# Tokenizer front of a fused model kernel: patch layout on 128 instead of 118 partitions, normalisation ahead of the eviction, window sum as additions

**Trace summary.** The page is one execution under the profiler, slowest core; times in us unless marked ns, Lnnn a source line. Parts: engine busy times, 40 slices in busy tenths (PEclk is TensorE's granted clock), DMA queues, the critical chain, the costliest instruction groups (busy, mean ns, idle before and its releaser), DMA issues. The chain is left out here.

```text
span 874.1 us, 21431 instructions
## 1 busy us (share of the span) xinstructions
PE 667.2 (76%) x8314; PEld 527.4 (60%) x8314; DVE 525.6 (60%) x1182; ACT 391.8 (45%) x926; POOL 295.9 (34%) x382
## 2 busy tenths in 40 slices
PE   0146619974457999999999999999997179999970
PEld 0135407753235777777777777777776158888850
DVE  4001415646345887888888788888774155766525
ACT  0001202221004666676666666666666035555533
POOL 0011702650227233433343334331000356667333
PEclk9767968977567999999999999999998569999995
DMA  2111327003290000000000000000000312222117
GB/s 57 63 73 53 101 87 258 8 1 122 76 317 12 9 14 15 20 14 15 14 20 14 15 15 20 15 14 14 15 20 14 84 55 74 68 93 70 50 60 275
DMA packets 33171, 51.02 MB, mean 58 GB/s; under 512 B 8876, under 2 KB 25644, under 8 KB 32334
## 3 DMA queue, kind: packets, MB, share of 16 engines
q1 hardware_dynamic: 28272, 39.38, 14.1%
q0 software_dynamic: 4800, 10.27, 3.9%
HBM read 36.71 MB, written 18.00 MB: 63 GB/s over the span
## 5 line engine op out<-in xcount | busy, mean ns | idle before, releaser
L1168 DVE TENSOR_REDUCE mx<-psS 82x8 f32<-82x656 f32 x128 | 106.5, 832 | 33.5 <-PE psS L970 33.5
L979 PE MATMUL psP<-ident_all,prob 82*82 82x82 f32 x1024 | 118.0, 238 | 9.1 <-ACT probT L1105 9.1
L1105 ACT ACTIVATE probT<-psP 82x328 f32<-82x328 f32 x256 | 112.7, 440 | 25.2 <-PE psP L979 25.2
L979 PEld LDWEIGHTS psP<-ident_all,prob 82*82 82x82 f32 x1024 | 90.6, 120 | 52.9 <-issue 29.0
L900 POOL TENSOR_TENSOR big<-big,po 128x256 f32<-128x256 f32 x41 | 29.8, 727 | 256.3 <-ACT po L1092 256.3
L1170 DVE TENSOR_TENSOR prob<-psS,mx 82x656 f32<-82x656 f32 x128 | 107.1, 837 | 4.4
L1097 ACT ACTIVATE prob<-prob 82x656 f32<-82x656 f32 x128 | 94.4, 738 | 0.0
L947 PE MATMUL psQ<-hT,wqkv 128*128 128x328 f32 x256 | 85.6, 459 | 0.6 <-ACT hT L1060 0.5
L251 PE MATMUL tk_ps<-cwT,big 118*128 118x256 f32 x180 | 47.5, 428 | 49.3 <-DMA big<-in_patches 48.8
L251 PEld LDWEIGHTS tk_ps<-cwT,big 118*128 118x128 f32 x180 | 38.9, 219 | 58.1 <-DMA big<-in_patches 34.0
L957 PE MATMUL psQ<-wqkv,hT 128*82 128x256 f32 x256 | 66.6, 383 | 0.0
(11 more groups left out here) (215 smaller groups left out, 1283.6 us busy)
## 6 DMA issues: line engine op xcount, KB each, us to landing
out<-big SPq DMA_DIRECT2D x41, 128.0 KB, 1.7
fused_rows<-in_txt SPq DMA_DIRECT2D x1, 4928.0 KB, 23.2
big<-entry_rows SPq DMA_DIRECT2D x6, 512.0 KB, 6.4
big<-in_patches SPq DMA_DIRECT2D x2, 1475.0 KB
big<-fused_rows SPq DMA_DIRECT2D x1, 2176.0 KB, 9.1
ex_w2aT<-in_w2aT SPq DMA_DIRECT2D x1, 2048.0 KB, 12.0
ex_w1b<-in_ff_w_B SPq DMA_DIRECT2D x2, 1024.0 KB, 19.0
out<-big SPq DMA_DIRECT2D x8, 256.0 KB, 4.8
```

What stands on the lines that cost most here:

```text
L979: mm = te.transpose(psP[0:T, s * T:s * T + T], prob[:, b % 2, g, s, :], ident_all[0:T, 0:T])
L1105: act.activation(probT[:, b % 2, g, :, :].rearrange("p s t -> p (s t)"), psP[0:T, 0:4 * T], ACT.Copy).then_inc(S["probT_ready"], 1)
L1168: v.tensor_reduce(mx[:, half, :, :], s4, X, ALU.max).then_inc(S["max_ready"], 1)
```

**Starting point.**

| | us |
|---|---|
| time, median of 3 | 879.19 (878.78 to 879.66) |
| the profiled execution's own time | 875.91 |
| its span | 874.1 |
| TensorE busy, share of the span | 667.2, 76% |
| VectorE busy | 525.6, 60% |
| last instruction of the tokenizer block | 233.4 |
| first attention instruction | 233.9 |

**Task.**

```python
# x (64, 3, 96, 96); C=256, PS=14 (patch), CS=3 (window side), 6x6 patches -> 2x2 windows of 9
pe   = conv(x, conv_w, stride 14)                 # 36 patches an image, 588 -> 256
red  = mean of pe over each 3x3 window            # (64, 4, 256)
win  = pe grouped by window                       # (64, 4, 9, 256)
q    = ln(red) @ la_wq
k, v = split(ln(win) @ la_wkv)                    # nine positions
agg  = softmax(q.k / 16 over the 9) . v
local_out = red + agg @ la_proj_w + la_proj_b
cls_out   = cls + attention(ln(cls) @ ga_wq, ln(local_out) @ ga_wkv) @ ga_proj_w + ga_proj_b
patch_out = local_out @ mod_w + mod_b
h = concat(patch_out, cls_out, txt)               # 82 tokens, then attention and experts
```

**Modification.** Three edits. PCH, the number of partitions that patches and convolution weights lie on, is 128 instead of 118, so the five chunks hold 640 rows of which 52 are zeros, instead of 590 with 2. In both item loops VectorE issues `normalise(n + 2)` before `consume(n)` (but for item 11). The sum of the nine weighted value tiles is three halving additions in place and a fourth with the ninth tile, instead of one reduction over a strided view.

```diff
-PCH = -(-PIX // 5)
+PCH = 128
...
             def window_sum(h):
                 if h == 1:
                     v.wait_ge(S["tail_ps"], 1)
-                chain(v.tensor_reduce(agg[:], kv[:, :, C:2 * C].rearrange("p n c -> p c n"), X, ALU.add))
+                vals = kv[:, :, C:2 * C]
+                chain(v.tensor_tensor(vals[:, 0:4, :], vals[:, 0:4, :], vals[:, 4:8, :], ALU.add))
+                chain(v.tensor_tensor(vals[:, 0:2, :], vals[:, 0:2, :], vals[:, 2:4, :], ALU.add))
+                chain(v.tensor_tensor(vals[:, 0, :], vals[:, 0, :], vals[:, 1, :], ALU.add))
+                chain(v.tensor_tensor(agg[:], vals[:, 0, :], vals[:, 8, :], ALU.add))
                 v.tensor_tensor(agg[:], agg[:], bkv_row[:, C:2 * C], ALU.add).then_inc(S["agg_ready"], 1)
...
             for n in range(10):
-                consume(n)
                 if n + 2 < 10:
                     normalise(n + 2)
+                consume(n)
                 if n >= 3:
                     dots(n - 3)
...
             for n in range(11, 22):
-                consume(n)
                 if n == 11:
+                    consume(n)
                     patch_row(0)
                 if n + 2 < 22:
                     normalise(n + 2)
+                if n > 11:
+                    consume(n)
```

**Forecast.** In the tokenizer TensorE was taken to set the pace only between waits for loads. Savings of 46 + 19 + 4 + 13 + 2 = 84 us, with some of the class branch, gave 793 us, range 780 to 808.

**Outcome.** Faster: a run takes 10.4% less time than it did.

| | before | after |
|---|---|---|
| time, median of 10 each | 879.03 us (875.2 to 882.9) | 786.8 us (785.2 to 793.3) |
| span of the profiled execution | 874.1 | 781.5 |
| tokenizer block (first attention instruction) | 233.9 | 140.4 |
| rest of the program | 640.2 | 641.1 |
| TensorE busy, whole span | 667.2 | 653.0 |

The ratio is 0.8963, 95% interval 0.8936 to 0.899: faster by 92 us. All of it lies in the tokenizer (233.9 - 140.4 = 93.5 us by the two profiles).

The account below looks back on a forecast made before the run.

Parts of the forecast that it names:

- TensorE sets the pace between waits: Tokenizer, the first 233 us: TensorE was taken to set the pace only between waits, and the waits to be for loads.
- Waits for patches: Tokenizer: with patches loaded in about 27 us instead of about 100, some 3 of 48.8 us stay, removing 46.
- The wait for the class-query weights: Tokenizer: TensorE's 19.2 us wait for these weights, queued behind the patches, was to go whole.
- Matmuls at the lower clock: Tokenizer: fewer cold matmuls behind the weights' wait, 674 ns against 428 for an average convolution, give about 4 us more.
- TensorE's waits for normalised tiles: Tokenizer item loops: normalising ahead of the eviction leaves some 3 of 16.6 us of waits for xn, removing 13.
- The sum over nine positions: Tokenizer: four additions take about 2.8 us where the sum took 4.07, so 2 us over both halves.
- The class branch: Some of the class branch was to shorten too, beyond the 84 us sum; some 2 us, from 84 to 86.

**Why the prediction was right.**

Forecast were 793 us, range 780 to 808, faster; measured 786.8. The main cause of the outcome is that the loads of the patches and the convolution weights kept only some 2 of the 16 DMA engines busy with 118 partitions (a share of 0.13) and keep all busy with 128. It is shown from three sides: with the layout alone changed the kernel took 807.5 us, 71 of the 92 us; with the whole change but 118 partitions kept, and each such load cut into 112 and 6 partitions, it took 786.9 us, as fast as the whole change; and with 124 partitions it took 816.3 us, at about 101 GB/s where 118 gave 54 and 128 393. That TensorE sets the pace between waits held too: no new wait of size came up in the tokenizer, and in its first three stages, up to the second half's softmax, TensorE was then busy for 92% of the time. The rest of the program kept its time (640.2 and 641.1 us).

The terms of the sum, in the order of the prediction:

- **Waits for patches, 46 us forecast.** 48.8 to 0.3 us, so 48.5. The forecast left 3 us, taking 215 GB/s from the text copy, the last load of the queue; the loads ran at about 400. The 215 were the copy's bytes over its time from issue to landing, 23.2 us, and the transfers themselves were faster: from 131 to 143 us of the old trace they moved 397 GB/s. The error was harmless, since 239 GB/s, with the loads cut in two, also left only 3.1 us of waiting.
- **The wait for the class-query weights, 19 us.** These weights are loaded behind the patches and were forecast to be in time once the patches are. 19.2 us to none.
- **Matmuls at the lower clock, 4 us.** This term was mis-sized: TensorE's busy time in the tokenizer fell from 121.5 to 109.3 us on the same instructions, 12 us. The step took only the matmuls right behind one pause, 674 ns each against 428, as slow. The clock was in fact below full over whole stages (0.77, 0.81 and 0.92 of 2.4 GHz granted on the mean in the first three before, 1.00 in all three after). More than half of it needs the reordering as well: with the layout alone changed, the last 34 us of the second half's pipeline still ran at 0.80, and TensorE was busy 6.8 us longer than with everything changed.
- **TensorE's waits for normalised tiles, 13 us.** 16.6 to 4.1, so 12.5. Alone, at 118 partitions, the reordering with the additions was worth 10 us, and once the loads were fast the same edits were worth 21. The traces show two reasons: with slow loads five of the microseconds only lengthened another wait (the one for the class-query weights, 19.2 to 24.4 us), and TensorE's matmuls did not get faster, where with fast loads they lost 6.8 us. The prediction added the terms as if each stood alone, which is right only as the layout is changed with them.
- **The sum over nine positions, 2 us.** About 1.1 us, in the second half, where the four additions took 2.78 us against 4.02 and TensorE waited 10.3 us for the sum instead of 11.4; in the first half they took 3.55 against 4.12 and convolutions ran on beside them.
- **The class branch.** The forecast took some 2 us more for it, from 84 to 86. In the tokenizer's last stage nothing of it shows: 27.1 us before, 27.0 after.

By the two profiles: 48.5 + 19.2 + 12.3 + 12.5 + 1.1 = 93.6 us, against 93.5 us that the tokenizer lost. So the forecast of 86 was short mainly by the 8 us of the clock term; the mechanism of the main terms was as forecast.

The Trainium skill, in "DMA: Bandwidth & Descriptors", the part on why a DMA increments its semaphore by 16, says that a transfer uses the largest number of engines up to 16 that divides the outermost dimension of both its sides. By that rule 118 gives 2, 124 gives 4, and 112 and 128 give 16. The shares of the engines' time agree: 0.13 with 118, 0.25 with 124, 1.06 with 128 and 1.04 with the loads cut into 112 and 6.

What stays open: the profiles of the layout alone and of the whole change also differed by 5 us behind the tokenizer, which was not followed up; the additions were not timed apart from the reordering; and the loads cut in two moved 239 GB/s, not 393, on engines as busy.

**What to carry to other kernels.**

Look at the DMA share of a slice and not only at whether a transfer is running: here one tenth with a full queue meant that some two engines carried it all, and everything queued behind waited as well. Choose the outermost dimension of a load as a multiple of 16, by padding or by cutting the load in two; both gave the same 787 us here. Gains of a reordering are to be read after the loads are right: before that, a part of them fell into the next wait here (5 us), and only with few gaps left on TensorE did its clock add to them (6.8 us).

**What was not expected of the hardware.**

GpSimd's and VectorE's additions slow each other. The kernel after, VectorE in the first half's sum (68.5 us on), then in the second half's (117.9 on), then GpSimd beside the first (start, duration):

```profile
69.77 1.10 DVE L650 TENSOR_TENSOR kv<-kv 128x512 f32<-128x512 f32 x1
70.91 0.83 DVE L651 TENSOR_TENSOR kv<-kv 128x256 f32<-128x256 f32 x1
```

```profile
119.19 0.69 DVE L650 TENSOR_TENSOR kv<-kv 128x512 f32<-128x512 f32 x1
119.91 0.43 DVE L651 TENSOR_TENSOR kv<-kv 128x256 f32<-128x256 f32 x1
```

```profile
63.56 0.73 POOL L193 TENSOR_TENSOR red<-pe 128x256 f32<-128x256 f32 x1 [5.33 <-ACT pe L427]
65.72 2.29 POOL L193 TENSOR_TENSOR red<-red,pe 128x256 f32<-128x256 f32 x1 [1.43 <-ACT pe L427]
...
69.34 2.12 POOL L193 TENSOR_TENSOR red<-red,pe 128x256 f32<-128x256 f32 x2
```

The same two additions take 1.93 us where GpSimd adds at the same time (two additions, 69.34 to 71.46) and 1.12 where it does not, and GpSimd's addition takes 2.29 us instead of 0.73 where it starts beside VectorE's weighting of 64.86 to 67.42, as it also did in the kernel before. The old reduction over one input did not slow beside GpSimd's additions (4.12 us in the first half, 4.02 in the second). The Trainium skill, "GPSIMD Engine Reference", in its specifications, says that GpSimd's interfaces to the on-chip buffer are shared with VectorE and that there is contention with VectorE instructions that have two inputs there; these rows agree. It takes 0.8 us of what the four additions would save in the first half. The addition of the bias row behind them, beside GpSimd too, takes 0.97 us against 0.49 before, so that with it the first half's sum takes 4.52 us where it took 4.61.
